# A two-layer mixture-of-LoRA kernel: the second layer's corrections in two rounds of four tiles, with unit 1's P1 and P6 moved forward and unit 0's last product moved back

## The chip, the cores and the metric

One core of one Trainium2 chip. The metric is the device time of one execution in microseconds, as the median of several runs. The kernel before takes 72.73 us (three runs, 72.65 to 73.02).

## What is computed

Two layers follow each other on 1024 tokens of 512 features; the result is added to x. Each layer is a dense product plus a low-rank part of eight experts of rank 16, of which each token uses the two with the highest logits, weighted by a softmax over the two:

```python
base   = x @ W.T                       # second layer: + b
logits = x @ Wr.T                      # first layer: + 5 * one_hot(language id)
topw, topi = top_k(logits, 2)
gates  = sum(one_hot(topi) * softmax(topw)[..., None], axis=-2)
h      = einsum('btd,erd->bter', x, A)
out    = base + 2 * einsum('bter,bte,eor->bto', h, gates, B)
# whole: x + layer2(layer1(x))
```

All products carry fp32 accuracy: each operand is split into a high and a low part (fp32r), and a product is three matmuls, high*high, high*low and low*high (`product`, L495 to L499).

## The kernel before

The two dense matrices are first multiplied with each other (`a_done`, `b_done`), so that a token's final value is x times a combined 512x512 matrix M, plus the first layer's gated rows g0 (128 of them, `gt_h[0]`, `gt_l[0]`) times a 128-row matrix, plus the second layer's gated rows g1 times `b2`, plus bias. The product x M is done as a 2x2 block scheme with seven products, in the manner of Strassen and Winograd: sums S1 to S4 of x's blocks (`xs`) and T1 to T4 of M's blocks (`mt`) are formed on VectorE, and products P1 to P7 are made by `p1` to `p7`. Each is done once for unit 0 and once for unit 1, a unit being 128 of the 256 output columns of a block. One product is six matmuls of 128x512.

PSUM has 8 banks. P1, P6 and P7 of a unit gather in one bank (`BANK_C22[u]`), P5 and P3 in `BANK_C12[u]`, P2 in `BANK_C11[u]`, P4 in `BANK_C21[u]`. After P1, P5, P6 and P7, ScalarE copies the bank to SBUF (`copy_term`, L244), and POOL adds the copies onto the result (`add_term`, L190). P6 waits on P1's copy, P7 on P6's, P3 on P5's, because each goes on in the bank being copied. Counts of the semaphore `term_out` stand for the order of these copies; `TERMS` numbers them.

The order of each engine's work is written out by hand and runs in that order. After P7(0) TensorE does P2(0), then transposes the first layer's gated rows of both halves (`transposes`, L581; eight transposes into the banks of `BANK_T`), then P4(0). ScalarE casts each half to the high part (`hi_gated`, semaphore `g_hi`), VectorE subtracts to get the low part (`lo_gated`, `g_lo`).

The second layer's small products (128 rows of h, 8 logits) were made from x alone for eight tiles of 128 tokens (`small_sums`), and what the first layer's gated rows add to them is the corrections (L589): per tile one 128x272 and one 128x136 matmul into a bank of its own. VectorE adds both parts of the banks to `small`, giving `second` (L366, L367), and counts `corr_added`. The rounds are tiles 0 to 2, 3 to 5, 6 and 7, all in banks 2 to 4, so that round n + 1 waits for the adds of round n. Between the rounds TensorE has other work: P1(1) after round 0 (behind a wait on `g_lo` 2), `lora1(0)` and `lora1(1)` after round 1, `lora1(2)` and `lora1(3)` after round 2. `lora1(n)` (L568) adds the first layer's gated rows onto output n, `lora2(n)` the second layer's. Then come P5(1), P6(1), P3(1), P7(1), the transposes of the second layer's gated rows, and the last products.

On VectorE, `gates(1)` (L355) holds the adds, after the first pair a subtraction that makes `b2_l` (L371), then top-2, the exponential's result from ScalarE (`exponential`, L235) and the gating of `second` (L401), whose halves the transposes wait for. In the last stage `finish` (L412) adds bias and result to each bank.

Of the kernel before, what the change touches and what calls it, by code (L numbers as in the profile page):

```python
# [4 lines left out]
P = 128  # L5
# [7 lines left out]
HALVES = 2  # L13
# [30 lines left out]
TERMS = {"P1": 0, "P5": 1, "P6": 2, "P7": 3}  # L44
# [3 lines left out]
BANK_C22, BANK_C12, BANK_C11, BANK_C21 = (5, 1), (6, 2), (7, 3), (0, 4)  # L48
BANK_T = (3, 1, 3, 4)

BANK_CORR = 2
CORRECTIONS = [(0, 3), (3, 6), (6, 8)]
# [12 lines left out]
def adaln_ffn(nc: bass.Bass, s1_d, xt_d, m1_d, m2b_d, b2_d, bias_d, ids_d, out_d):  # L65
# [6 lines left out]
    with ExitStack() as ctx:  # L72
# [90 lines left out]

        def sync_program(sp):

            for n, (k, a, b) in enumerate(S1_LOADS):
                sp.dma_start(s1[:, k, a:b], s1_d[k, :, a:b]).then_inc(in_s1[n], 16)
            sp.dma_start(m2b, m2b_d).then_inc(in_m2b, 16)
            sp.dma_start(m1[:], m1_d).then_inc(in_m1, 16)
            sp.dma_start(ids[:], ids_d).then_inc(in_ids, 16)  # L170
            for h in range(HALVES):
                sp.dma_start(xt[:, h], xt_d[h]).then_inc(in_x[h], 16)
            sp.dma_start(b2[:], b2_d).then_inc(in_b2, 16)
            sp.dma_start(bias[:], bias_d).then_inc(in_bias, 16)
            for n, (_, h, j, _, a, b) in enumerate(FINALS):
                if n < LAST_TWO:
                    sp.wait_ge(z_out, n + 1)
                else:
                    sp.wait_ge(z_out_a, n - LAST_TWO + 1)
                sp.dma_start(out_d[h, j, :, a:b], result[:, h, j, a:b]).then_inc(stored, 16)  # L180
            sp.wait_ge(stored, 16 * len(FINALS))

        def gpsimd_program(pool):
# [6 lines left out]
            def add_term(u, term, h, j):  # L190
                n = 4 * u + TERMS[term]
                pool.wait_ge(term_out, n + 1)
                nc.gpsimd.tensor_tensor(result[:, h, j, :], result[:, h, j, :], terms[:, n, :],  # L193
                                        ALU.add).then_inc(x_plus, 1)
# [13 lines left out]
            add_term(1, "P5", 1, 3)  # L208
            add_term(1, "P6", 0, 3)
            add_term(1, "P7", 1, 1)  # L210

        def scalar_program(act):
# [31 lines left out]
            def copy_term(u, term, bank):  # L244
                n = 4 * u + TERMS[term]
# [52 lines left out]
            copy_term(0, "P7", BANK_C22[0])  # L298
            hi_gated(0, 0)
            hi_gated(0, 1)  # L300
            copy_term(1, "P1", BANK_C22[1])
            copy_term(1, "P5", BANK_C12[1])
            exponential(1)
            copy_term(1, "P6", BANK_C22[1])
            copy_term(1, "P7", BANK_C22[1])
# [9 lines left out]
        def vector_program(dve):  # L315
# [39 lines left out]
            def gates(layer):  # L355
# [6 lines left out]
                else:  # L362
                    for n, (a, b) in enumerate(CORRECTIONS):
                        dve.wait_ge(corr_done, n + 1)
                        banks = ps[:, BANK_CORR:BANK_CORR + b - a, 0:2 * SM]
# [6 lines left out]
                    dve.wait_ge(corr_added, len(CORRECTIONS))  # L372
# [121 lines left out]
        def tensor_program(pe):  # L494
# [49 lines left out]
            def p6(u):  # L544
                pe.wait_ge(s_lo, 2)
                pe.wait_ge(t_lo, 2)
                pe.wait_ge(term_out, 4 * u + 1)
                block_product(BANK_C22[u], s_block(2), t_block(u, 2), False, True).then_inc(term_done, 1)

            def p7(u):  # L550
                pe.wait_ge(s_lo, 3)
                pe.wait_ge(t_lo, 3)
                pe.wait_ge(term_out, 4 * u + 3)
                block_product(BANK_C22[u], s_block(3), t_block(u, 3), False, True).then_inc(term_done, 1)

            def p3(u):
                pe.wait_ge(s_lo, 4)
                pe.wait_ge(term_out, 4 * u + 2)
# [9 lines left out]
            def lora1(n):  # L568
                u, h, j, bank, a, b = FINALS[n]
                if bank == BANK_C22[u]:  # L570
                    pe.wait_ge(term_out, 4 * u + 4)
# [17 lines left out]
            def corrections(n):  # L589

                a, b = CORRECTIONS[n]
                for i in range(a, b):
                    h, c = i // TILES, (i % TILES) * P
                    bank = BANK_CORR + i - a
# [61 lines left out]
            p2(0)  # L656
# [4 lines left out]
            p4(0, BANK_C21[0])  # L661
# [4 lines left out]
            pe.wait_ge(g_lo, 2)  # L666
            p1(1)
# [3 lines left out]
            lora1(1)  # L671
            pe.wait_ge(corr_added, 2)
            corrections(2)
            lora1(2)
            lora1(3)
            pe.wait_ge(corr_added, 3)
            p5(1)
            p6(1)
            p3(1)
            p7(1)  # L680
            transposes(1, 0)
            transposes(1, 1)
            lora1(4)
# [58 lines left out]
```

## Time and profile before

| what | value |
|---|---|
| median of three runs | 72.73 us (72.65 to 73.02) |
| the profiled execution | 72.34 us, its span 71.0 us |
| TensorE matmul busy | 68.0 us (96%), 398 matmuls |
| weight loads busy | 59.5 us (84%) |
| VectorE / ScalarE / POOL busy | 51.0 / 33.0 / 10.9 us |
| the chain that ended last | TensorE 96%, ScalarE 1% |
| granted TensorE clock | full speed in every slice |

All rows come from the one profiled execution. PE is TensorE's matmuls, PEld its weight loads (which overlap the matmuls), DVE is VectorE, ACT ScalarE, POOL GpSimd. A matmul's record lasts longer than its share of the engine, since matmuls are pipelined; the distance from one start to the next is what it costs. In the names, `cw`, `xt`, `mt`, `s`, `zb` and `m2b` are operands of the products (`m2b_h`, `m2b_l` hold the first layer's gated rows at this stage), `ps` is PSUM.

### The profile page before, as it was taken

What the parts mean: (1) busy time and instruction counts of PE and PEld (TensorE: products, weight loads), DVE (VectorE), ACT (ScalarE), POOL (GpSimd) and SP (SyncE); (2) the same over time, 40 slices, a digit from 0 to 9 for tenths busy, and PEclk for the clock granted to TensorE, in tenths of its full rate; (3) what the DMA queues carried; (4) which work ended last, traced back from release to release, by engine and by line L of the source; (5) the groups of instructions that cost most, each with busy time, mean ns of one, the idle gap of its engine ahead of it and who ended that gap; (6) DMA issues with size and microseconds to landing.
All of it is one profiled execution on the core that took longest, in us unless ns stands there. A gap on an engine that the chain in (4) does not pass through costs nothing.

```text
span 71.0 us, 1111 instructions
## 1 busy us (share of the span) xinstructions
PE 68.0 (96%) x398; PEld 59.5 (84%) x398; DVE 51.0 (72%) x127; ACT 33.0 (46%) x60; POOL 10.9 (15%) x15
## 2 busy tenths in 40 slices
PE   5999999999999999999999999999999999999970
PEld 2369999999999999999878878877788787888950
DVE  0074399669999999999999863695988533079930
ACT  5266584689989992694545036030033080000050
POOL 4000000000000000000000029960000499300000
PEclk9999999999999999999999999999999999999999
DMA  0999999991000000000000000000000000008877
GB/s 7 303 280 354 371 422 415 434 364 34 0 0 0 5 0 0 0 0 0 0 0 9 0 0 0 0 0 5 0 0 0 0 9 0 0 0 307 330 292 253
DMA packets 3173, 7.45 MB, mean 105 GB/s; under 512 B 608, under 2 KB 992, under 8 KB 2912
## 3 DMA queue, kind: packets, MB, share of 16 engines
q1 hardware_dynamic: 3168, 7.38, 27.9%
q8 instruction: 3, 0.05, 0.3%
q14 instruction: 2, 0.02, 0.1%
HBM read 5.28 MB, written 2.10 MB: 104 GB/s over the span
## 4 chain that ended last, share of the span: by engine, by line
PE 96%; ACT 1%; issue 0%
PE ps L497 25%; PE ps L499 25%; PE ps L498 25%; PE ps L604 4%; PE ps L620 4%; PE ps L621 4%; PE ps L617 4%; PE ps L585 2%; PE ps L595 2%; PE ps L612 1%; PE ps L597 1%; ACT xt L312 1%
## 5 line engine op out<-in xcount | busy, mean ns | idle before, releaser
L193 POOL TENSOR_TENSOR xt<-xt,s 128x512 f32<-128x512 f32 x8 | 10.1, 1294 | 49.6 <-DVE gated L401 49.6
L326 DVE TENSOR_TENSOR s_l<-s,s_h 128x1024 fp32r<-128x1024 f32 (+6 forms) x12 | 10.2, 869 | 6.4 <-ACT s_h L252 6.4
L248 ACT COPY s<-ps 128x512 f32<-128x512 f32 x8 | 4.7, 587 | 15.1 <-PE ps L499 15.1
L497 PE MATMUL ps<-cw,xt_h 128*128 128x272 f32 x32 | 9.3, 289 | 0.0
L498 PE MATMUL ps<-cw,xt_h 128*128 128x272 f32 x32 | 9.2, 288 | 0.0
L499 PE MATMUL ps<-cw,xt_l 128*128 128x272 f32 x32 | 9.2, 287 | 0.0
L416 DVE SCALAR_TENSOR_TENSOR xt<-ps,bias,xt 128x512 f32<-128x512 f32 x7 | 4.9, 748 | 3.4 <-PE ps L499 3.4
L252 ACT CAST s_h<-s 128x256 fp32r<-128x256 f32 (+5 forms) x8 | 4.7, 621 | 3.7 <-DMA s<-in_s 3.7
L498 PEld LDWEIGHTS ps<-cw,xt_h 128*128 128x128 f32 x32 | 6.0, 189 | 0.0
L499 PEld LDWEIGHTS ps<-cw,xt_l 128*128 128x128 f32 x32 | 6.0, 188 | 0.0
L497 PEld LDWEIGHTS ps<-cw,xt_h 128*128 128x128 f32 x32 | 6.0, 188 | 0.0
L498 PE MATMUL ps<-m2b_l,s_h 128*128 128x256 f32 x20 | 5.6, 281 | 0.0
L497 PE MATMUL ps<-m2b_h,s_h 128*128 128x256 f32 x20 | 5.6, 281 | 0.0
L499 PE MATMUL ps<-m2b_h,s_l 128*128 128x256 f32 x20 | 5.6, 279 | 0.0
L312 ACT ACTIVATE xt<-ps,bias 128x256 f32<-128x256 f32 x2 | 0.9, 474 | 9.9 <-PE ps L499 9.9
L225 ACT CAST s_h<-s 128x1024 fp32r<-128x1024 f32 x4 | 4.2, 1059 | 1.9 <-DVE s L332 1.9
L620 PE MATMUL ps<-s_l,s_h 128*128 128x392 f32 x14 | 4.8, 342 | 0.0
L326 DVE TENSOR_TENSOR xt_l<-xt,xt_h 128x1024 fp32r<-128x1024 f32 x4 | 4.8, 1218 | 0.0
L621 PE MATMUL ps<-s_h,s_l 128*128 128x392 f32 x14 | 4.8, 341 | 0.0
L499 PE MATMUL ps<-s_h,mt_l 128*128 128x512 f32 x12 | 4.7, 395 | 0.0
L497 PE MATMUL ps<-s_h,mt_h 128*128 128x512 f32 x12 | 4.7, 393 | 0.0
L498 PE MATMUL ps<-s_l,mt_h 128*128 128x512 f32 x12 | 4.7, 391 | 0.0
(122 smaller groups left out, 171.1 us busy)
## 6 DMA issues: line engine op xcount, KB each, us to landing
xt<-in_xt SPq DMA_DIRECT2D x2, 1024.0 KB, 9.7
out<-xt SPq DMA_DIRECT2D x7, 256.0 KB, 2.0
s<-in_s SPq DMA_DIRECT2D x2, 516.0 KB, 5.7
m2b<-in_m2b SPq DMA_DIRECT2D x1, 512.0 KB, 6.8
s<-in_s SPq DMA_DIRECT2D x1, 324.0 KB, 3.9
m<-in_m SPq DMA_DIRECT2D x1, 272.0 KB, 7.0
s<-in_s SPq DMA_DIRECT2D x1, 260.0 KB, 2.7
s<-in_s SPq DMA_DIRECT2D x1, 256.0 KB, 2.9
```

The lines of the kernel that those rows point to most:

```text
L193: nc.gpsimd.tensor_tensor(result[:, h, j, :], result[:, h, j, :], terms[:, n, :], ALU.add).then_inc(x_plus, 1)
L225: nc.scalar.copy(xs_h[:, n - 1], xs[:, n - 1]).then_inc(s_hi, 1)
L248: nc.scalar.copy(terms[:, n, :], ps[:, bank, :]).then_inc(term_out, 1)
L252: nc.scalar.copy(s1_h[:, k, a:b], s1[:, k, a:b]).then_inc(s1_hi, 1)
L326: return nc.vector.tensor_tensor(out, whole, hi.bitcast(f32), ALU.subtract)
L416: nc.vector.scalar_tensor_tensor(result[:, h, j, a:b], ps[:, bank, a:b], bias[:, j:j + 1], result[:, h, j, a:b], ALU.add, ALU.add).then_in ...
L497: nc.tensor.matmul(out, lhs[0], rhs[0], start=start, stop=False, skip_group_check=again)
L498: nc.tensor.matmul(out, lhs[0], rhs[1], start=False, stop=False, skip_group_check=again)
L499: return nc.tensor.matmul(out, lhs[1], rhs[0], start=False, stop=stop, skip_group_check=again)
L604: nc.tensor.matmul(ps[:, BANK_B[4], :], ones[0], ones[1], start=True, stop=True)
L620: nc.tensor.matmul(ps[:, d, 0:RA], weight(k, d)[0], m2a(k)[1], start=False, stop=False)
L621: nc.tensor.matmul(ps[:, d, 0:RA], weight(k, d)[1], m2a(k)[0], start=False, stop=False)
```

## The change

The corrections are done in two rounds of four tiles (a half each) in banks 1 to 4. To free the banks, unit 1's P1, P6 and P7 gather in bank 0 instead of 1, unit 0's P4 goes to bank 1 instead of 0, and the second transposed half of layer one to bank 4 instead of 1; the fourth tile of round 0 therefore waits for `g_lo` 2. TensorE's order becomes: P7(0), P1(1), transposes, P2(0), round 0, P6(1), round 1, lora1(0), lora1(1), P7(1), P4(0) (behind a wait for the adds of round 1), lora1(2), lora1(3), P5(1), transposes, P3(1), lora1(4), and so on as before. ScalarE's copies and POOL's additions of unit 1 follow in the order P1, P6, P7, P5; P1's copy goes ahead of the casts of the first layer's gated rows, and the exponential of the second layer stands between the copies of P6 and P7.

```diff
--- before.py
+++ after.py
@@ -41,15 +41,15 @@
 
 
 
-TERMS = {"P1": 0, "P5": 1, "P6": 2, "P7": 3}
+
+TERMS = ({"P1": 0, "P5": 1, "P6": 2, "P7": 3}, {"P1": 4, "P6": 5, "P7": 6, "P5": 7})
 
 BANK_B = (5, 6, 0, 1, 7)
 BANK_SMALL = (2, 3, 4)
-BANK_C22, BANK_C12, BANK_C11, BANK_C21 = (5, 1), (6, 2), (7, 3), (0, 4)
-BANK_T = (3, 1, 3, 4)
-
-BANK_CORR = 2
-CORRECTIONS = [(0, 3), (3, 6), (6, 8)]
+BANK_C22, BANK_C12, BANK_C11, BANK_C21 = (5, 0), (6, 2), (7, 3), (1, 4)
+BANK_T = (3, 4, 3, 4)
+
+BANK_CORR = (1, 2, 3, 4)
 BANK_LAST = 5
 Q = HT // 2
 
@@ -161,6 +161,9 @@
         stored = sem("stored")
         dve_step = sem("dve_step")
 
+        def term(u, name):
+            return TERMS[u][name]
+
         def sync_program(sp):
 
             for n, (k, a, b) in enumerate(S1_LOADS):
@@ -187,8 +190,8 @@
             nc.gpsimd.affine_select(out=ident[:], in_=ident[:], compare_op=ALU.not_equal, fill=1.0, base=0,
                                     pattern=[[-1, P]], channel_multiplier=1).then_inc(ident_set, 1)
 
-            def add_term(u, term, h, j):
-                n = 4 * u + TERMS[term]
+            def add_term(u, name, h, j):
+                n = term(u, name)
                 pool.wait_ge(term_out, n + 1)
                 nc.gpsimd.tensor_tensor(result[:, h, j, :], result[:, h, j, :], terms[:, n, :],
                                         ALU.add).then_inc(x_plus, 1)
@@ -205,9 +208,9 @@
             add_term(0, "P7", 1, 0)
             pool.wait_ge(gated_done, 4)
             add_term(1, "P1", 0, 1)
-            add_term(1, "P5", 1, 3)
             add_term(1, "P6", 0, 3)
             add_term(1, "P7", 1, 1)
+            add_term(1, "P5", 1, 3)
 
         def scalar_program(act):
 
@@ -241,8 +244,8 @@
                 act.wait_ge(tr_done, n + 1)
                 nc.scalar.copy(gt_h[layer][:, h, :], ps[:, BANK_T[n], :]).then_inc(g_hi, 1)
 
-            def copy_term(u, term, bank):
-                n = 4 * u + TERMS[term]
+            def copy_term(u, name, bank):
+                n = term(u, name)
                 act.wait_ge(s_lo, n // 2 + 1)
                 act.wait_ge(term_done, n + 1)
                 nc.scalar.copy(terms[:, n, :], ps[:, bank, :]).then_inc(term_out, 1)
@@ -296,13 +299,13 @@
             copy_term(0, "P6", BANK_C22[0])
             exponential(0)
             copy_term(0, "P7", BANK_C22[0])
+            copy_term(1, "P1", BANK_C22[1])
             hi_gated(0, 0)
             hi_gated(0, 1)
-            copy_term(1, "P1", BANK_C22[1])
+            copy_term(1, "P6", BANK_C22[1])
+            exponential(1)
+            copy_term(1, "P7", BANK_C22[1])
             copy_term(1, "P5", BANK_C12[1])
-            exponential(1)
-            copy_term(1, "P6", BANK_C22[1])
-            copy_term(1, "P7", BANK_C22[1])
             hi_gated(1, 0)
             hi_gated(1, 1)
             act.wait_ge(in_bias, 16)
@@ -360,16 +363,17 @@
                                                         ALU.mult, ALU.add))
                     rows, scores = small[:, :, 0:ER], logit
                 else:
-                    for n, (a, b) in enumerate(CORRECTIONS):
+                    for n in range(HALVES):
+                        a, b = TILES * n, TILES * (n + 1)
                         dve.wait_ge(corr_done, n + 1)
-                        banks = ps[:, BANK_CORR:BANK_CORR + b - a, 0:2 * SM]
+                        banks = ps[:, BANK_CORR[0]:BANK_CORR[-1] + 1, 0:2 * SM]
                         then(add(second[:, a:b, :], banks[:, :, 0:SM], small[:, a:b, SM:2 * SM]))
                         add(second[:, a:b, :], banks[:, :, SM:2 * SM], second[:, a:b, :]).then_inc(corr_added, 1)
                         if n == 0:
                             dve.wait_ge(in_b2, 16)
                             dve.wait_ge(b2_hi, 1)
                             lo(b2_l[:], b2[:], b2_h[:]).then_inc(b2_lo, 1)
-                    dve.wait_ge(corr_added, len(CORRECTIONS))
+                    dve.wait_ge(corr_added, HALVES)
                     rows, scores = second[:, :, 0:ER], second[:, :, ER:SM]
                 for i in range(NB):
                     last = nc.vector.max(top[:, i, :], scores[:, i, :])
@@ -544,18 +548,18 @@
             def p6(u):
                 pe.wait_ge(s_lo, 2)
                 pe.wait_ge(t_lo, 2)
-                pe.wait_ge(term_out, 4 * u + 1)
+                pe.wait_ge(term_out, term(u, "P1") + 1)
                 block_product(BANK_C22[u], s_block(2), t_block(u, 2), False, True).then_inc(term_done, 1)
 
             def p7(u):
                 pe.wait_ge(s_lo, 3)
                 pe.wait_ge(t_lo, 3)
-                pe.wait_ge(term_out, 4 * u + 3)
+                pe.wait_ge(term_out, term(u, "P6") + 1)
                 block_product(BANK_C22[u], s_block(3), t_block(u, 3), False, True).then_inc(term_done, 1)
 
             def p3(u):
                 pe.wait_ge(s_lo, 4)
-                pe.wait_ge(term_out, 4 * u + 2)
+                pe.wait_ge(term_out, term(u, "P5") + 1)
                 block_product(BANK_C12[u], s_block(4), m22_block(u), False, False)
 
             def p2(u):
@@ -568,7 +572,7 @@
             def lora1(n):
                 u, h, j, bank, a, b = FINALS[n]
                 if bank == BANK_C22[u]:
-                    pe.wait_ge(term_out, 4 * u + 4)
+                    pe.wait_ge(term_out, term(u, "P7") + 1)
                 rows = [t[:, KC, C0 + j * P:C0 + (j + 1) * P] for t in (cw_h, cw_l)] if j < 2 else \
                        [t[:, 2, (j - 2) * P:(j - 1) * P] for t in (zb_h, zb_l)]
                 product(ps[:, bank, a:b], rows, [t[0][:, h, a:b] for t in (gt_h, gt_l)], False, False, True)
@@ -586,12 +590,12 @@
                                                ident[:])
                 last.then_inc(tr_done, 1)
 
-            def corrections(n):
-
-                a, b = CORRECTIONS[n]
-                for i in range(a, b):
-                    h, c = i // TILES, (i % TILES) * P
-                    bank = BANK_CORR + i - a
+            def corrections(h):
+
+                for i in range(TILES):
+                    c, bank = i * P, BANK_CORR[i]
+                    if h == 0 and bank == BANK_T[1]:
+                        pe.wait_ge(g_lo, 2)
                     nc.tensor.matmul(ps[:, bank, 0:2 * SM].rearrange("p (s c) -> p s c", s=2), gt_h[0][:, h, c:c + P],
                                      cw[:, :, KC, SM:2 * SM], start=True, stop=False, skip_group_check=True)
                     last = nc.tensor.matmul(ps[:, bank, 0:SM], gt_l[0][:, h, c:c + P], cw_h[:, KC, SM:2 * SM],
@@ -653,33 +657,30 @@
             p6(0)
             p3(0)
             p7(0)
-            p2(0)
+            p1(1)
             pe.wait_ge(small_out, NB)
             pe.wait_ge(ident_set, 2)
             transposes(0, 0)
             transposes(0, 1)
-            p4(0, BANK_C21[0])
+            p2(0)
 
 
             pe.wait_ge(g_lo, 1)
             corrections(0)
-            pe.wait_ge(g_lo, 2)
-            p1(1)
+            p6(1)
             pe.wait_ge(corr_added, 1)
             corrections(1)
             lora1(0)
             lora1(1)
+            p7(1)
             pe.wait_ge(corr_added, 2)
-            corrections(2)
+            p4(0, BANK_C21[0])
             lora1(2)
             lora1(3)
-            pe.wait_ge(corr_added, 3)
             p5(1)
-            p6(1)
-            p3(1)
-            p7(1)
             transposes(1, 0)
             transposes(1, 1)
+            p3(1)
             lora1(4)
             lora1(6)
             pe.wait_ge(g_lo, 3)
```

## Rows read from the trace of the kernel before

**Rows 1.** Busy us of PE, PEld, DVE, ACT, POOL (instructions); clock, DMA share, GB/s
```profile
40.95:61.63 20.68, 20.68 (x108) 17.00 (x107) 12.44 (x46) 5.10 (x10) 10.05 (x8) 1.00 0.00 1
```

**Rows 2.** Waits, whole span: who waited for whom, us in total, times, longest
```profile
PEld ps L595 <- DVE second L329: 0.6, 2, 0.3
...
DVE den L391 <- ACT expd L237: 0.5, 1, 0.5
```

**Rows 3.** Timeline of TensorE's matmuls around the three rounds: start us, us, what
```profile
44.64 0.29 PE L595 MATMUL ps<-cw,m2b_h 128*128 128x272 f32 x1
...
45.31 0.44 PE L497 MATMUL ps<-xt_h,cw 128*128 128x512 f32 x1
45.59 0.40 PE L498 MATMUL ps<-xt_l,cw 128*128 128x512 f32 x1
...
46.52 0.40 PE L499 MATMUL ps<-xt_h,cw 128*128 128x512 f32 x1
46.76 0.39 PE L595 MATMUL ps<-cw,m2b_h 128*128 128x272 f32 x1
...
47.53 0.44 PE L497 MATMUL ps<-m2b_h,cw 128*128 128x512 f32 x1
...
48.74 0.40 PE L499 MATMUL ps<-m2b_h,zb_l 128*128 128x512 f32 x1
49.00 0.40 PE L595 MATMUL ps<-cw,m2b_h 128*128 128x272 f32 x1
...
49.54 0.44 PE L497 MATMUL ps<-m2b_h,cw 128*128 128x512 f32 x1
```

**Rows 4.** Timeline of the weight loads; in brackets idle time before and its releaser
```profile
43.14 0.19 PEld L497 LDWEIGHTS ps<-xt_h,mt_h 128*128 128x128 f32 x1
...
46.76 0.19 PEld L595 LDWEIGHTS ps<-cw,m2b_h 128*128 128x128 f32 x1 [0.28 <-DVE second L329]
...
49.00 0.19 PEld L595 LDWEIGHTS ps<-cw,m2b_h 128*128 128x128 f32 x1 [0.30 <-DVE second L329]
...
58.72 0.19 PEld L497 LDWEIGHTS ps<-xt_h,cw 128*128 128x128 f32 x1 [0.18 <-DVE g_l L326]
```

**Rows 5.** Timeline of VectorE, first layer's last casts to second layer's gating
```profile
43.70 1.29 DVE L326 TENSOR_TENSOR m2b_l<-ps,m2b_h 128x512 fp32r<-128x512 f32 x2 [1.71 <-ACT m2b_h L242]
45.51 0.58 DVE L329 TENSOR_TENSOR second<-ps,small 128x408 f32<-128x408 f32 x1 [0.52 <-PE ps L597]
46.13 0.58 DVE L329 TENSOR_TENSOR second<-ps,second 128x408 f32<-128x408 f32 x1
46.62 1.22 DVE L326 TENSOR_TENSOR b_l<-b,b_h 128x512 fp32r<-128x512 f32 x1
...
50.22 0.44 DVE L329 TENSOR_TENSOR second<-ps,second 128x272 f32<-128x272 f32 x1
...
54.67 1.29 DVE L401 TENSOR_TENSOR gated<-second,gate 128x512 f32<-128x512 f32 x2
```

**Rows 6.** Groups of VectorE's adds by shape: count, busy us, mean ns, idle before
```profile
L329 DVE TENSOR_TENSOR second<-ps,second 128x408 f32<-128x408 f32 x2 | 1.2, 582 | 0.1
...
L329 DVE TENSOR_TENSOR second<-ps,small 128x272 f32<-128x272 f32 x1 | 0.4, 443 | 0.8 <-PE ps L597 0.8
```

**Rows 7.** Timeline of TensorE: transposes of unit 0, last product before unit 1's
```profile
42.37 1.04 PE L585 MATMUL ps<-ident,gated 128*128 128x128 f32 x8
...
56.31 0.39 PE L499 MATMUL ps<-s_h,mt_l 128*128 128x512 f32 x1
```

**Rows 8.** Timeline of ScalarE: casts of gated, copy of P7(1)
```profile
43.01 1.08 ACT L242 CAST m2b_h<-ps 128x512 fp32r<-128x512 f32 x2 [1.21 <-PE ps L585]
...
56.79 0.59 ACT L248 COPY s<-ps 128x512 f32<-128x512 f32 x1 [2.19 <-PE ps L499]
```

**Rows 9.** Timeline near the end: VectorE's first four finishes, then TensorE's last P4 half
```profile
62.64 2.77 DVE L416 SCALAR_TENSOR_TENSOR xt<-ps,bias,xt 128x512 f32<-128x512 f32 x4 [3.38 <-PE ps L499]
...
65.76 0.28 PE L497 MATMUL ps<-xt_h,mt_h 128*128 128x256 f32 x1
```

## What was predicted, before the changed kernel was run

> **What bounds the kernel now.** I read the busy time of each engine in the stretch that the change touches first, because a share over the whole span hides stages with different limits. From 40.95 to 61.63 us TensorE is busy 20.68 of 20.68 us, VectorE 12.44 and ScalarE 5.10, at a granted clock of 1.00, its upper level [rows 1]. So only TensorE's own time counts, and the change neither adds nor removes a product: it can act only through the time that TensorE loses to waits. The second view is the list of waits. TensorE's weight loads waited for VectorE's adds of `second` twice, 0.6 us in all [rows 2]; the reader should not book that as 0.6 us lost, since a weight load normally starts early, beside the product before it. The third view, TensorE's matmuls in order of time, shows the loss itself. Round 0 was not held: three tiles from 44.64 to the next product at 45.31, 0.67 us. Rounds 1 and 2 were: 46.76 to 47.53 is 0.77 us for three tiles, and 49.00 to 49.54 is 0.54 us for two, where two would take 0.67 - 0.24 = 0.43. The products before them would have made room at 46.52 + 0.235 = 46.755 and 48.74 + 0.235 = 48.975 [rows 3]. Held rounds therefore cost 0.005 + 0.10 and 0.025 + 0.11, together **0.24 us**.
>
> The weight loads give a rule for what a late release costs. At 58.72 a load was held for 0.18 us, its product would have started at 58.82, and nothing was lost [rows 4]; at 46.76 the load came 0.10 us later against its product and 0.10 us was lost. So the loss is the load's start minus (natural start of its matmul minus 0.10 us). A load starts some 0.05 us after the release: the add that began at 46.13 and took 0.58 ended at 46.71, the load went at 46.76 [rows 4, 5].
>
> **The rounds as such.** Eight tiles are corrected before and after, with the same two matmuls each. A tile costs about 0.24 us of TensorE, and of the first tile in a round 0.05 us moves behind the round (45.31 to 45.59 is 0.28 us where other products are 0.235 apart [rows 3]). Two rounds of four or three of 3, 3 and 2 are both 1.92 us: nothing is gained but the 0.24 us of holds.
>
> **What now covers the first round's adds.** Before, one product P1(1) lay between rounds 0 and 1; after, one product P6(1) does. The cover is the same six matmuls, about 1.39 us and the 0.05 from the round, but the adds are longer. One of 128x408 takes 582 ns, one of 128x272 443 [rows 6]: a slope near 1.0 ns per element, so 128x544 comes to 0.72 us, and the start-to-start step from 0.62 (45.51 to 46.13) to 0.76. Bounds for this form, which does not occur before: 0.58 (no more than three tiles) and 0.89 (two times the 272 form); I take 0.72 by the slope.
> The timetable: the product after the transposes is now P2(0) and ends near 44.66, P4(0)'s end being 44.64. Four tiles take 0.67 + 0.24 = 0.91, so P6(1) starts at 45.57 and would end at 47.01. The last correction matmul starts near 45.51; the adds began 0.27 us after the start of the last one before, hence 45.78, and end at 45.78 + 0.76 + 0.72 = 47.26. The load goes at 47.31 where 46.91 would have been free: **0.40 us lost**. The next product starts at 47.31 + 0.77 + 0.24 = 48.32.
>
> *The skill on this.* What the rows show: both held loads start after the release, and the loaded round is 0.10 us longer [rows 3, 4]. The Trainium skill, "TensorE: Matmul & The Clock Gate", Part 2, step 1, says that TensorE pulls a weight load ahead of matmuls in flight. Had that held across a wait too, this hold would be 0.30 and the whole sum 0.10 lower; the rows decide for 0.40.
> The Trainium skill, "Perfetto Trace Analysis", Optimizing Scalar/DVE Operations, speaks against this change: where VectorE is not saturated but causes bubbles elsewhere, splitting its instructions may finish work sooner. The same section says that grouping pays where the engine is saturated. VectorE's 12.44 busy us of 20.68 [rows 1] put this case under the first.
>
> **Second round.** The cover is now lora1(0), lora1(1) and P7(1), 2.8 us, for adds that end near 48.32 + 0.21 + 0.76 + 0.72 = 50.01. P4(0) wants their bank at about 51.15: no hold. The subtraction for `b2_l` stands between the two pairs of adds: 1.22 us from about 47.17 [rows 5] is over at 48.39, before round 1 has been multiplied (48.53), so it costs nothing; without that cover it would delay gates only.
>
> **The gates come earlier, and nobody on the path asks for them.** The last adds ended at 50.22 + 0.44 = 50.66 before and will end at 50.01. The exponential stands ahead of the copies of P7(1) and P5(1) now, so VectorE's wait of 0.5 us for it [rows 2] should go too. Gating, which ended at 54.67 + 1.29 = 55.96 [rows 5], ends near 54.9. Its readers, the transposes, started 0.235 us after the matmul of 56.31, at 56.54, unheld [rows 7] and would start at 55.33 in the new order: worth nothing to TensorE, and 0.5 us or more is left before they would be held. POOL's four adds start earlier as well; the last must wait for P5(1)'s copy, well ahead of their use.
>
> **Copies and casts on ScalarE.** P1(1)'s copy now goes ahead of the casts of gated unit 0. A copy starts 0.48 us after the start of its product's last matmul (56.31 and 56.79 [rows 7, 8]). That matmul starts at 42.14, as the transposes follow at 42.37, so the copy starts at 42.62. ScalarE starts the next operation 0.49 us after one of this size (two casts in 1.08 us, each 0.59 [rows 8]), so the cast goes at 43.11; the cast went at 43.01. The casts and the VectorE subtractions (first at 43.70, two in 1.29 us [rows 5]) shift by 0.10: the first ends at 44.49, load at 44.55, limit 44.66 - 0.10 = 44.56: no loss, with no margin. The second ends at 45.09; tile 3's load, behind the added wait for it, is due near 45.26. What is queued behind this wait is the whole of TensorE, and here it costs nothing unless the casts slip by 0.12 more. Bounds of this part: 0 and 0.10. I take 0.
>
> **P5(1) to P3(1).** Before, P6 lay between P5 and P3 and covered P5's copy. After, only the eight transposes do. From 48.32: two lora1 products 1.44, P7(1) 1.39, P4(0) 1.39, two lora1 1.40, P5(1) 1.39, so transposes start at 55.33. P5(1)'s last matmul starts at 55.10, its copy at 55.58, ends at 55.58 + 0.59 = 56.17, and P3(1)'s load goes at 56.22. After the transposes a load went 0.77 us behind the first one (42.37 to 43.14 [rows 4, 7]), here 56.10. **0.12 us lost**; bounds 0 (copy 0.12 earlier) and 0.25. The casts behind that copy start at 56.09 instead of the 55.97 that the transposes would allow, and P2(1), their reader, is 2.7 us away.
>
> **The end.** The last stage is unchanged and TensorE leads it: VectorE's first four finishes take 2.77 us from 62.64 and end at 65.41, and P4's half that needs their bank starts at 65.76 [rows 9]. Both shift together.
>
> **Sum.** 0.40 + 0.12 - 0.24 = +0.28 us. The profiled execution took 72.34 us (span 71.0, 1.34 around it); it becomes 72.62. The median of the runs shown is 72.73, 0.39 above that execution, and the forecast on it is **73.0 us**. About 0.5% (0.36 us) is what a measurement of this kernel can tell from no change.
>
> **Rivals.**
> (a) *The holds vanish.* Were the adds done before P6(1) ends, the kernel would win back all that is lost now: -0.24, 72.5 us. For it: one round fewer. Against it: they would need 0.40 us less than the slope gives, and even the 408 form, 0.58 instead of 0.72 twice, leaves 0.12 lost. Even this case is under 0.5%, since TensorE loses no more than 0.24 us there. A gain over 0.5% would need something that no row shows.
> (b) *The holds add up, slower by over 0.5%.* One mechanism: P1(1)'s copy delays the casts by 0.2 rather than 0.1, because the cast waits for the copy's full 0.59 us and not for its 0.49. Round 0 is then held by 0.1, TensorE's whole queue with it: +0.38, 73.1 us. It decides from 0.08 us above my sum. For it: my margin at 44.56 is 0.01. Against it: on ScalarE one operation follows the next after 0.49 us.
> (c) *Part of the hold is hidden.* If loads are pulled past the wait or P5's copy is in time, the sum is 0.16 to 0.18: 72.9 us, still within 0.5%.
> (d) *The gates were late before.* If TensorE had in fact waited for gating, over 1 us would be won. TensorE's transposes began on their natural beat [rows 7].
>
> **Chances.** The forecast with (c): 0.58. (b) and other slips of its size: 0.34. (a): 0.06, within 0.5%. (d), the only gain beyond it: 0.02. So faster 0.02, same 0.64, slower 0.34. The range: the low end is (a) with the spread of medians, 72.6; the high end takes the upper bounds (0.10 at round 0, 0.13 more at P3) on top of the forecast, 73.24, and the spread between runs (72.65 to 73.02), to 73.4.
>
> **What would show it.** Right: a weight load of round 1 that waits about 0.5 us for `second`, its matmul about 0.3 us after P6(1)'s natural end; adds of 128x544 near 0.72 us; a wait of P3(1)'s first load for ScalarE's copy; no wait of VectorE for the exponential; transposes unheld. Wrong: a free round 1, a P3 load on its beat, a hold at tile 3 of round 0, or transposes held by gating.

## The result, and the profile of the changed kernel

The changed kernel takes 73.23 us (median of 22 runs), the kernel before, run beside it, 73.01. The two medians lie 0.22 us apart. The ratio of the two kernels, taken from all these runs, is 1.0052, with a 95% interval from 1.0027 to 1.0077; on 73.01 us that is slower by 0.38 us (0.20 to 0.56). The profiled execution takes 72.75 us, its span 71.4, against 72.34 and 71.0.

Two executions of one kernel differ by more than the effect, as the runs of before range from 72.35 to 73.42 us. In the profiles this spread lies ahead of the change: the first product behind P7(0) starts at 40.95 us in the profile of before, at 41.02 in that of after, and anywhere from 41.3 to 42.05 in the profiles of the experiments below. So I measure one **stretch**, from the start of that product to the start of the first lora2 product. It holds the same matmuls in all kernels here. It is 20.68 us before (40.95 to 61.63) and 20.99 after: +0.31 us. From its end to the start of the last matmul it is 6.84 us before and 6.88 after. These 0.04 us go with the new order, as the nine kernels in the new order all have 6.88 and the two in the old order 6.84; no load is held there, and why the matmuls are a little further apart is open.

The stretch in the changed kernel, busy us by engine as in [rows 1]:

```profile
41.02:62.01 20.99, 20.86 (x108) 17.11 (x107) 11.68 (x44) 5.10 (x10) 10.03 (x8) 1.00 0.01 1
```

TensorE is no longer busy in all of it (20.86 of 20.99), and VectorE has less to do (11.68 for 12.44), for the most part because the subtraction for `b2_l` takes 0.70 us instead of 1.22. From the list of waits of the changed kernel, which answers to [rows 2]:

```profile
ACT expd L240 <- DVE diff L384: 3.1, 1, 3.1
...
PEld ps L599 <- DVE second L332: 0.6, 1, 0.6
...
PEld ps L599 <- DVE m2b_l L329: 0.2, 1, 0.2
PEld ps L501 <- issue: 0.2, 1, 0.2
```

VectorE's wait for the exponential is gone; ScalarE now waits for VectorE instead. TensorE's waits for `second` are one instead of two, of the same 0.6 us in all, and two small ones are new: one at round 0, for the low part of the gated rows, and one of P3(1), which the list puts down to "issue", so that its cause has to be found otherwise. What each costs is seen in TensorE's matmuls in order of time [rows 3, 7]:

```profile
44.65 0.33 PE L599 MATMUL ps<-cw,m2b_h 128*128 128x272 f32 x1
...
46.82 0.39 PE L503 MATMUL ps<-s_h,mt_l 128*128 128x512 f32 x1
47.34 0.39 PE L599 MATMUL ps<-cw,m2b_h 128*128 128x272 f32 x1
...
48.34 0.45 PE L501 MATMUL ps<-m2b_h,cw 128*128 128x512 f32 x1
...
55.15 0.39 PE L503 MATMUL ps<-s_h,mt_l 128*128 128x512 f32 x1
55.38 1.03 PE L589 MATMUL ps<-ident,gated 128*128 128x128 f32 x8
56.36 0.47 PE L501 MATMUL ps<-s_h,zb_h 128*128 128x512 f32 x1
56.66 0.40 PE L502 MATMUL ps<-s_l,zb_h 128*128 128x512 f32 x1
```

and in its weight loads [rows 4]:

```profile
44.59 0.19 PEld L599 LDWEIGHTS ps<-cw,m2b_h 128*128 128x128 f32 x1 [0.20 <-DVE m2b_l L329]
...
47.34 0.19 PEld L599 LDWEIGHTS ps<-cw,m2b_h 128*128 128x128 f32 x1 [0.56 <-DVE second L332]
...
55.15 1.03 PEld L589 LDWEIGHTS ps<-ident,gated 128*128 128x128 f32 x8
56.33 0.19 PEld L501 LDWEIGHTS ps<-s_h,zb_h 128*128 128x128 f32 x1 [0.15 <-issue]
```

By the rule of the prediction (the load's start minus the natural start of its matmul less 0.10 us) round 0 loses 0.04 us, as its load starts at 44.59 and its natural start is 44.65, where P2(0) has made room; round 1 loses 47.34 - (46.82 + 0.23 - 0.10) = 0.39; and P3(1), whose load would have come 0.77 us behind the first transpose, at 56.15, has its second matmul at 56.66 where 56.49 was due: 0.17 (an unheld second matmul comes 1.11 us behind the first transpose: 42.37 and 43.48 before). Together 0.60 us.

VectorE's adds, the subtraction for `b2_l` and the gating of the changed kernel, in order of time [rows 5, 6]:

```profile
45.80 0.72 DVE L332 TENSOR_TENSOR second<-ps,small 128x544 f32<-128x544 f32 x1 [0.67 <-PE ps L601]
46.56 0.72 DVE L332 TENSOR_TENSOR second<-ps,second 128x544 f32<-128x544 f32 x1
47.20 0.70 DVE L329 TENSOR_TENSOR b_l<-b,b_h 128x512 fp32r<-128x512 f32 x1
...
49.30 0.72 DVE L332 TENSOR_TENSOR second<-ps,second 128x544 f32<-128x544 f32 x1
...
53.60 1.29 DVE L405 TENSOR_TENSOR gated<-second,gate 128x512 f32<-128x512 f32 x2
```

and ScalarE's first cast, exponential, copy of P5(1) and last casts [rows 8]:

```profile
43.15 1.08 ACT L245 CAST m2b_h<-ps 128x512 fp32r<-128x512 f32 x2
...
50.94 0.21 ACT L240 ACTIVATE expd<-diff 128x8 f32<-128x8 f32 x1 [3.06 <-DVE diff L384]
...
55.63 0.59 ACT L251 COPY s<-ps 128x512 f32<-128x512 f32 x1 [3.61 <-PE ps L503]
56.11 1.08 ACT L245 CAST g_h<-ps 128x512 fp32r<-128x512 f32 x2
```

To be seen are the adds of 128x544 at 0.72 us each; their end at 46.56 + 0.72 = 47.28, 0.06 us ahead of the held load; and P5(1)'s copy, which ends at 55.63 + 0.59 = 56.22, 0.11 us ahead of P3(1)'s load.

### The profile page after: what moved, and what is told of

It is laid out like the page before. It is cut to its first block, busy times and chain, and to the rows that moved or that the text cites. A ratio compares the mean times of both kernels' runs of the same rounds, so it can differ in the third digit from the quotient of the medians.

```text
span 71.4 us, 1110 instructions
## 1 busy us (share of the span) xinstructions
PE 68.2 (95%) x398; PEld 59.6 (83%) x398; DVE 50.2 (70%) x125; ACT 32.9 (46%) x60; POOL 10.9 (15%) x15
## 4 chain that ended last, share of the span: by engine, by line
PE 88%; DMA 4%; DVE 2%; ACT 1%; SPq 1%; issue 0%
PE ps L501 24%; PE ps L503 24%; PE ps L502 24%; DMA s<-in_s 4%; PE ps L621 4%; PE ps L625 4%; PE ps L624 3%; PE ps L589 2%; PE ps L599 2%; DVE second L332 2%; PE ps L601 1%; ACT xt L315 1%; ACT s_h L255 1%; SPq L170 1%
```

## The experiments

The theory throughout is that TensorE's work is fixed and only loads held past their natural start cost time. Ratios are to the kernel before, run on the same chip. Diffs of the x kernels are against the changed kernel, if nothing else is said, and `...` stands for lines left out.

**More cover for round 0's adds (x_cover).**

```diff
             p6(1)
+            lora1(0)
             pe.wait_ge(corr_added, 1)
             corrections(1)
-            lora1(0)
             lora1(1)
```

> The changed kernel with lora1(0) moved ahead of round 1, so that P6(1) and lora1(0) cover the adds of round 0. Theory (holds): the changed kernel loses 0.38 us only because its adds of 128x544 outlast P6(1); with 0.70 us more cover the load of round 1 is not held, and the stretch from the first product behind P7(0) to the first lora2 product goes from 20.99 to about 20.61 us; ratio to before about 0.999 to 1.000. Rival (the four-bank round itself, or what moved with it, is slower wherever it stands): the stretch stays near 20.99 and the ratio near 1.005. What is left in the theory: 0.17 us at P3(1) and 0.04 at round 0.

Measured: the stretch is 20.60 us, ratio 0.9977 (0.9945 to 1.0010). TensorE's matmuls across the start of round 1:

```profile
48.29 0.40 PE L503 MATMUL ps<-m2b_h,cw 128*128 128x512 f32 x1
48.52 0.29 PE L599 MATMUL ps<-cw,m2b_h 128*128 128x272 f32 x1
```

0.23 us from one to the next is the natural beat. The whole 0.39 us was the wait of round 1 for the adds; the round in four banks costs nothing by itself.

**Another product behind the transposes (x_l6_first).**

```diff
             transposes(1, 1)
+            lora1(6)
             p3(1)
             lora1(4)
-            lora1(6)
```

> The changed kernel with lora1(6) moved ahead of P3(1), right behind the second transposes; it needs only P7(1)'s copy, long done. Theory (P3(1) waits for ScalarE's copy of P5(1), 0.17 us lost): the load behind the transposes goes on its beat, 0.77 us after the first transpose, the stretch falls from 20.99 to about 20.82, ratio to before about 1.003. Rival (the transposes slow whatever product follows them, or TensorE waited for the gating): the product behind the transposes still starts 0.98 us after the first of them, and the stretch stays at 20.99.

Measured: stretch 20.79 us, ratio 1.0004 (0.9964 to 1.0044); the runs alone can't tell 0.2 us, the trace does. Its weight loads:

```profile
55.79 1.03 PEld L589 LDWEIGHTS ps<-ident,gated 128*128 128x128 f32 x8
56.78 0.19 PEld L501 LDWEIGHTS ps<-m2b_h,zb_h 128*128 128x128 f32 x1
```

The product's load comes 0.99 us behind the first load of the transposes, as in the kernel before (56.31 and 57.30), instead of 1.18 in the changed kernel. The 0.2 us was P3(1)'s own wait and neither the transposes nor the gating.

**All three holds covered (x_both).** The two moves, and in ScalarE's order:

```diff
-            copy_term(1, "P1", BANK_C22[1])
             hi_gated(0, 0)
             hi_gated(0, 1)
+            copy_term(1, "P1", BANK_C22[1])
             copy_term(1, "P6", BANK_C22[1])
```

> Both moves together, and ScalarE's copy of P1(1) put behind the two casts of the gated rows. Theory: all three holds go (0.38, 0.17 and 0.04), the stretch is the work alone, 20.40 to 20.45 us against 20.68 before and 20.99 after; ratio to before 0.996 to 0.998. Rival (the holds move elsewhere, as the copy of P1(1) now comes later for P6(1), or the gates or casts become the bound): a new wait of TensorE appears and the stretch stays above 20.6.

Measured: 72.49 us, ratio 0.9936 (0.9904 to 0.9967), the stretch 20.37 us:

```profile
42.05:62.42 20.37, 20.37 (x108) 17.24 (x107) 11.72 (x44) 4.99 (x10) 10.06 (x8) 1.00 0.01 1
```

TensorE is busy in all of it and no load in it is held. This is faster than the kernel before by the ratio, and than both by the stretch: 0.31 us less than before and 0.62 less than after. How near the next limit is can be read from VectorE's last add and its gating:

```profile
50.59 0.72 DVE L332 TENSOR_TENSOR second<-ps,second 128x544 f32<-128x544 f32 x1
...
54.89 1.29 DVE L405 TENSOR_TENSOR gated<-second,gate 128x512 f32<-128x512 f32 x2
```

and from the weight loads of the transposes and of the product behind them:

```profile
55.74 1.03 PEld L589 LDWEIGHTS ps<-ident,gated 128*128 128x128 f32 x8
56.73 0.19 PEld L501 LDWEIGHTS ps<-m2b_h,zb_h 128*128 128x128 f32 x1
```

The gating is two operations of 0.69 us. The first ends at 55.58, and the load that needs it starts at 55.74. The second ends at 56.18, and the fifth transpose's load, the first that needs it, starts 0.55 us behind the first load, at 56.29. With the 0.05 us from a release to a load, 0.06 us is left: gates later than that would hold the transposes.

**The changed order with three rounds (x_three_rounds).** The rounds are (0, 3), (3, 6), (6, 8) in banks 2 to 4, with the banks of the transposes and the waits to match:

```diff
-BANK_T = (3, 4, 3, 4)
+BANK_T = (3, 1, 3, 4)
-BANK_CORR = (1, 2, 3, 4)
+BANK_CORR = (2, 3, 4)
+CORRECTIONS = [(0, 3), (3, 6), (6, 8)]
...
             p6(1)
+            pe.wait_ge(g_lo, 2)
             pe.wait_ge(corr_added, 1)
             corrections(1)
             lora1(0)
             lora1(1)
-            p7(1)
             pe.wait_ge(corr_added, 2)
+            corrections(2)
+            p7(1)
             p4(0, BANK_C21[0])
...
+            pe.wait_ge(corr_added, 3)
             p5(1)
```

> The order of the changed kernel, but rounds of three, three and two tiles in banks 2 to 4 as before, the third round behind lora1(1). Theory: the adds of 128x408 take 0.58 us instead of 0.72; rounds 1 and 2 are each held by about 0.10 to 0.13 as in the kernel before, P3(1) by 0.17 as in the changed one; the stretch is 20.80 to 20.87 us, the ratio to before 1.001 to 1.003. If merging the rounds was no part of the loss, the stretch stays at 20.99.

Measured: stretch 20.87 us, ratio 1.0038 (0.9996 to 1.0080). The weight loads of rounds 1 and 2 and of P3(1):

```profile
47.63 0.19 PEld L598 LDWEIGHTS ps<-cw,m2b_h 128*128 128x128 f32 x1 [0.34 <-issue]
...
49.86 0.19 PEld L598 LDWEIGHTS ps<-cw,m2b_h 128*128 128x128 f32 x1 [0.28 <-DVE second L333]
...
56.96 0.19 PEld L501 LDWEIGHTS ps<-s_h,zb_h 128*128 128x128 f32 x1
```

VectorE's last add of round 0:

```profile
46.94 0.58 DVE L333 TENSOR_TENSOR second<-ps,second 128x408 f32<-128x408 f32 x1
```

Round 1 loses 0.16 us where two rounds lose 0.39, round 2 0.11, P3(1) 0.18, round 0 0.04 as in the changed kernel: 0.49 in all, and 20.87 - 0.49 = 20.38. The rounds' own holds are 0.27 us in two against 0.39 in one. One thing was off: round 1's load comes 0.11 us behind the end of the adds (47.52) and not 0.05. In front of it stands a satisfied wait, for `g_lo` 2, and then the one that holds it, as `s_lo` stands ahead of the held wait of P3(1). The loads that came after 0.05 or 0.06 us have the held wait alone or first. So some 0.05 of the 0.27 is the added wait (the next experiment tests this reading), and merging accounts for 0.12 us as run and for 0.17 without the added wait. The ratio alone can't tell this kernel from the changed one.

**One wait instead of two in front of P3(1) (x_p3_one_wait).**

```diff
             def p3(u):
-                pe.wait_ge(s_lo, 4)
+                if u == 0:
+                    pe.wait_ge(s_lo, 4)
                 pe.wait_ge(term_out, term(u, "P5") + 1)
```

> The changed kernel without P3(1)'s wait for s_lo 4, which P3(0) has already done on the same engine; P3(1) then has one wait in front of it, for P5(1)'s copy, instead of two. In the traces so far a load behind one wait starts 0.05 to 0.06 us after the release and one behind two waits 0.11 us. Theory: the load goes 0.06 us behind the end of the copy and 0.12 us is lost instead of 0.17; the product starts 0.92 to 0.94 us after the first transpose instead of 0.98; the stretch is 20.94. Rival (a release by ScalarE reaches TensorE later than one by VectorE): the distance stays 0.11 us and the stretch 20.99.

Measured: stretch 20.94 us. Its weight loads of the transposes and of P3(1):

```profile
55.45 1.03 PEld L590 LDWEIGHTS ps<-ident,gated 128*128 128x128 f32 x8
56.57 0.19 PEld L501 LDWEIGHTS ps<-s_h,zb_h 128*128 128x128 f32 x1
```

ScalarE's copy of P5(1):

```profile
55.93 0.59 ACT L251 COPY s<-ps 128x512 f32<-128x512 f32 x1 [3.61 <-PE ps L503]
```

The copy ends at 56.52, the load goes at 56.57: 0.05 us, with 0.12 us lost (56.57 against 55.68 + 0.77). ScalarE's release is as quick as VectorE's; the other wait, satisfied long before, cost 0.05 us. The start of the matmul itself, which I expected 0.92 to 0.94 us behind the transposes' first, is 0.89: here the first matmul's start isn't where a hold is read, the load and the second matmul are. There is one execution of this kernel and no ratio.

**Smaller adds (x_split_adds).** Each round's adds are done in two pairs of tiles. The subtraction for `b2_l` stands behind the second pair of round 0, and the wait ahead of round 1 is replaced by one ahead of each pair:

```diff
-                    for n in range(HALVES):
-                        a, b = TILES * n, TILES * (n + 1)
+                    for n in range(2 * HALVES):
+                        a, b = 2 * n, 2 * (n + 1)
...
-                        if n == 0:
+                        if n == 1:
                             dve.wait_ge(in_b2, 16)
...
                     if h == 0 and bank == BANK_T[1]:
                         pe.wait_ge(g_lo, 2)
+                    if h == 1 and i % 2 == 0:
+                        pe.wait_ge(corr_added, 1 + i // 2)
...
-                last.then_inc(corr_done, 1)
+                    if i % 2 == 1:
+                        last.then_inc(corr_done, 1)
...
             p6(1)
-            pe.wait_ge(corr_added, 1)
             corrections(1)
```

> The changed kernel with the adds of each round in two pairs of tiles (128x272 instead of 128x544, eight adds instead of four), each released when its two tiles are multiplied, and round 1 waiting for each pair by itself. Theory: the first pair is added by the time P6(1) ends and the second 0.1 us or more before its bank is wanted, so round 1 is not held; the stretch falls from 20.99 to about 20.61, as with the longer cover; ratio to before 0.997 to 1.000. Rival (VectorE is slower as a whole with small adds and this comes back on TensorE): the gates end some 0.4 us later and TensorE waits at the transposes, the stretch stays above 20.8.

Measured: stretch 20.60 us, ratio 1.0005 (0.9964 to 1.0045). VectorE's adds of round 0 and what follows them:

```profile
46.15 0.44 DVE L332 TENSOR_TENSOR second<-ps,small 128x272 f32<-128x272 f32 x1 [0.19 <-PE ps L603]
46.62 0.44 DVE L332 TENSOR_TENSOR second<-ps,second 128x272 f32<-128x272 f32 x1
46.98 0.43 DVE L332 TENSOR_TENSOR second<-ps,small 128x272 f32<-128x272 f32 x1
47.45 0.44 DVE L332 TENSOR_TENSOR second<-ps,second 128x272 f32<-128x272 f32 x1
47.80 0.93 DVE L329 TENSOR_TENSOR b_l<-b,b_h 128x512 fp32r<-128x512 f32 x1
```

The first pair is free at 47.06, the second at 47.89, and no load of round 1 is held. Twice the instructions, each of 0.44 us, cost VectorE 0.26 us more in this round (46.15 to 47.89 is 1.74 us, where the changed kernel takes 1.48) and TensorE nothing. Nor do the gates come later, as the rival had it: the gating starts at 53.96, 12.11 us into the stretch, where it starts 12.58 in in the changed kernel, whose round 1 is held. The runs don't separate this kernel from before or from after; the trace does.

**The gates later (x_b2_late).** The subtraction for `b2_l` behind the second round's adds:

```diff
-                        if n == 0:
+                        if n == 1:
                             dve.wait_ge(in_b2, 16)
```

> The changed kernel with the subtraction that makes b2_l behind the second round's adds instead of between the rounds, which puts the second layer's gates 0.6 to 0.7 us later. Theory (the gates have 0.5 us or more to spare before the transposes): at most 0.05 us is lost, the stretch stays at 20.99 to 21.04. Rival (an earlier gating is what the order is worth): the transposes start later by about the delay, the stretch is 21.4 or more.

Measured: stretch 20.99 us, ratio 1.0068 (1.0031 to 1.0104), as the changed kernel's. VectorE's subtraction and gating in this kernel:

```profile
50.56 0.68 DVE L329 TENSOR_TENSOR b_l<-b,b_h 128x512 fp32r<-128x512 f32 x1
...
54.69 1.29 DVE L405 TENSOR_TENSOR gated<-second,gate 128x512 f32<-128x512 f32 x2
```

TensorE's transposes:

```profile
55.98 1.04 PE L589 MATMUL ps<-ident,gated 128*128 128x128 f32 x8
```

Gating starts 13.06 us into the stretch (54.69 less 41.63) instead of 12.58 (53.60 less 41.02), 0.48 us later, and the transposes start as far into it as ever (14.35 and 14.36). I had expected the gates 0.6 to 0.7 us later; the subtraction takes 0.68 us here.

So 0.48 us of what the change gains for the gates is worth nothing. That doesn't hold for all of it. The gating's second half ends at 54.89 in the changed kernel, and the fifth transpose's load starts at 55.70, so that it would be held if the gating ended after 55.65: 0.76 us is spare. (In x_three_rounds the first half ends at 55.78 and the transposes' load goes at 55.83, at the limit.) Before, the gating started 13.72 us into the stretch, 1.14 later than 12.58, and the transposes 15.59 in. They have moved forward by 1.23 us, and with the gates left in their old place they would be held for some 0.4 us. This is an estimate from these rows and was not run; x_three_both below shows such a hold.

**The kernel before with its cover moved (y_before_cover).** Against the kernel before:

```diff
             p1(1)
+            lora1(0)
             pe.wait_ge(corr_added, 1)
             corrections(1)
-            lora1(0)
             lora1(1)
+            lora1(2)
             pe.wait_ge(corr_added, 2)
             corrections(2)
-            lora1(2)
             lora1(3)
             pe.wait_ge(corr_added, 3)
             p5(1)
```

> The kernel before with lora1(0) moved between P1(1) and round 1 and lora1(2) between lora1(1) and round 2; lora1(3) stays last. Theory: both holds of the kernel before (0.24 us together) go, its stretch falls from 20.68 to about 20.44 us, ratio 0.996 to 0.998, with three rounds kept. Rival (three rounds carry a loss of their own, or the gates, which come some 0.4 us later here, hold the transposes): the stretch stays at 20.6 or above.

Measured: stretch 21.04 us, ratio 1.0060 (1.0024 to 1.0096), slower where I expected faster. Its held loads:

```profile
49.96 0.19 PEld L595 LDWEIGHTS ps<-cw,m2b_h 128*128 128x128 f32 x1 [0.28 <-DVE second L329]
...
51.66 0.19 PEld L497 LDWEIGHTS ps<-s_h,mt_h 128*128 128x128 f32 x1 [0.70 <-DVE second L329]
```

I had overlooked that P5(1) goes into bank 2 and waits for the third round's adds, which lora1(2) and lora1(3) had covered. Its load comes at 51.66 where 51.00 + 0.23 - 0.10 = 51.13 was free: 0.53 us. Round 1 is free now, round 2, with as much cover as before, still loses 0.10. Work moved ahead of one wait is taken from behind another.

**Three rounds with all holds covered (x_three_both).** x_three_rounds with lora1(6) and P1(1)'s copy placed as in x_both, and, against x_three_rounds:

```diff
             p6(1)
+            lora1(0)
             pe.wait_ge(g_lo, 2)
             pe.wait_ge(corr_added, 1)
             corrections(1)
-            lora1(0)
             lora1(1)
+            p7(1)
             pe.wait_ge(corr_added, 2)
             corrections(2)
-            p7(1)
             p4(0, BANK_C21[0])
```

> Three rounds (three, three and two tiles) in the order of the changed kernel, with all holds covered: P6(1) and lora1(0) ahead of round 1, lora1(1) and P7(1) ahead of round 2, P4(0), lora1(2) and lora1(3) ahead of the bank that P5(1) takes over, lora1(6) ahead of P3(1), the copy of P1(1) behind the casts. Theory (the number of rounds costs TensorE nothing, only uncovered waits do): the stretch is that of two rounds with all holds covered, 20.37 to 20.42 us, no load is held, ratio to before 0.995 to 0.998. Rival (each round costs something of its own): the stretch is 20.45 or more with no wait to see.

Measured: 74.04 us, ratio 1.0141 (1.0088 to 1.0194), the stretch 21.84 us. Up to the transposes the theory holds: no load is held, and from the start of the stretch to where they would have started is 13.95 us (41.55 to 55.50) where x_both takes 13.92, so a third round costs TensorE at most 0.03 us of its own. But the third round, covered by 2.1 us of products, ends late, and the gates with it. VectorE's last add and its gating:

```profile
51.95 0.44 DVE L333 TENSOR_TENSOR second<-ps,second 128x272 f32<-128x272 f32 x1
...
55.96 1.29 DVE L405 TENSOR_TENSOR gated<-second,gate 128x512 f32<-128x512 f32 x2
```

The first four weight loads of the transposes:

```profile
56.70 0.42 PEld L589 LDWEIGHTS ps<-ident,gated 128*128 128x128 f32 x4 [1.48 <-DVE gated L405]
```

The last add ends 10.84 us into the stretch (52.39), 1.58 later than in x_both (51.31, or 9.26), and the transposes wait 1.4 us for the gating. Here the gates bound the kernel. I had expected a stretch of 20.37 to 20.42 us with no load held, for I had counted holds of the rounds and no longer the chain behind them. It also shows what two rounds can be good for: covered, they leave the gates in time; three, covered in this order, don't.

## Why the prediction was right, and where it missed

The forecast was +0.28 us, 73.0 us on the median of before as it then stood, with the range 72.6 to 73.4; measured are 73.23 us, +0.31 in the stretch, +0.22 between medians and +0.38 (0.20 to 0.56) by the ratio. The sign and the mechanism were right, with two terms too small, named below. The absolute time says less than the difference: the median of before itself rose from 72.73 to 73.01 us with more runs, as much as the whole effect. Whether the loss is under 0.5%, which I had given the larger chance, or over it is not settled: the ratio, 0.52%, lies just over it, its interval (0.27% to 0.77%) on both sides, and the traces (0.31 + 0.04 us) just under. By its steps:

- *Only held loads cost time.* Shown to 0.05 us. The stretch less its holds is 20.35 to 20.39 us in eight kernels in the changed order and 20.4 in x_three_both, whatever was held.
- *The same work in both orders.* Nearly so. In the old order the stretch less its holds is 20.44 us before (20.68 - 0.24) and 20.41 in y_before_cover (21.04 - 0.63), a little more than in the new order. Around the first transposes, where nothing is held, the new order is quicker by some 0.03 us ahead of them (1.39 for 1.42) and 0.03 behind (2.24 for 2.27); after the stretch it is slower by 0.04. Why is open.
- *The holds before, 0.24 us.* Read from one trace by the same rule as all others here. No run took all holds out of the old order.
- *Round 1, 0.40 us.* Measured 0.39; adds of 128x544 taken at 0.72 us, measured 0.72. x_cover and x_split_adds remove all of it. The case that the holds vanish, (a), didn't come.
- *Weight loads.* Held loads go behind the release and 0.10 us of the load is then exposed: from 47.34 to the next product at 48.34 is 1.00 us, where four tiles of round 0 take 0.95, of which 0.04 is their own late load. The Trainium skill, "TensorE: Matmul & The Clock Gate", Part 2, step 1, has loads pulled ahead of matmuls in flight. The trace agrees for loads on their beat: in the changed kernel the load for the matmul at 46.82 starts at 46.59, beside the matmul of 46.58. Of the held loads none starts before its release in any trace here.
- *Splitting against grouping.* The Trainium skill, "Perfetto Trace Analysis", Optimizing Scalar/DVE Operations, holds that smaller instructions may end a bubble of another engine where VectorE isn't saturated. The trace of x_split_adds agrees: 0.39 us back.
- *Round 0's casts, taken at 0.* **This step missed by 0.04 us.** I had put the load at 44.55 and its limit at 44.56. With the 0.07 us off by which this profile enters the stretch later, the load went at 44.52 and the limit was 44.48. I had taken the 0.237 us per matmul that P2(0) has in its old place both for P1(1), which now stands there, and for P2(0) behind the transposes; both ran at 0.23. So the transposes came 0.03 earlier, which is why the casts slipped by 0.07 against before and not by 0.10, and P2(0) ended 0.08 earlier. The mechanism of case (b), a cast delayed by 0.2, didn't come.
- *P5(1) to P3(1), taken at 0.12.* **The other term that was mis-sized: it measured 0.17.** The copy's length and start were right. The release reached TensorE 0.11 us after the copy's end where I had taken 0.05 from a load with one wait in front of it; P3(1) has a satisfied one ahead of it. x_p3_one_wait shows 0.12.
- *The gates are earlier and it is worth nothing.* Shown by x_b2_late for 0.48 us of it. The slack I gave, 0.5 us or more, stands; it is 0.76. But the gates come 1.14 us earlier, and as the transposes do too, by 1.23, the order needs the rest.
- *The subtraction for b2_l, 1.22 us.* It took 0.70. As it was hidden either way, the sum doesn't change.

With both corrections my sum would have been 0.39 + 0.04 + 0.17 - 0.24 = 0.36 us, the bound itself. The stretch shows 0.31; the 0.05 between them is the work that I had taken as the same in both orders. That the forecast of 0.28 lies so near 0.31 is in part luck, for I missed 0.08 of holds one way and these 0.05 the other.

## What to carry to other kernels

Where one engine is busy throughout, write down for each of its waits when the release comes and when its load would have gone; the sum of these differences is what a reordering can win or lose, and here it gave the result within 0.1 us, with an effect of 0.3. Merging rounds makes each wait longer for the same cover, so compare the longer operation with the work that stands in front of the wait, and give the wait work from elsewhere before removing rounds. Then follow the work that was moved to what it covered before, and the chain behind the last round to its reader: the two expectations that failed outright (y_before_cover and x_three_both) came from leaving one of these out.

## What the runs showed of the hardware that I had not expected

- A wait that was satisfied long before and stands ahead of the one that holds a TensorE instruction costs about 0.05 us. For P3(1) one run shows this by taking the wait out; for round 1 of x_three_rounds it is the same reading, not tested by itself. The load comes 0.11 us behind the release with it (P3(1) in the changed kernel, round 1 in x_three_rounds) and 0.05 to 0.06 where the held wait is the only one (x_p3_one_wait and all other rounds). Satisfied waits behind the held one add nothing that shows: P5(1) in y_before_cover has two of them, and its load goes at 51.66, 0.05 us after the adds' end at 51.61.
- VectorE's subtraction of 128x512 with both inputs in SBUF is stretched by POOL's adds, and not by a share: in all ten kernels in which it starts before POOL's fourth add has ended, it ends 0.55 us behind the end of that add, however early it started. (Four of the ten start only some 0.15 us before that end and would end about there anyway; the others bear the reading.) Before, it starts at 46.62 and ends at 47.84, POOL's adds at 47.29; after, it starts at 47.20 and ends at 47.90, POOL's at 47.34. In x_split_adds it takes 0.93 us (to 48.73, POOL's adds to 48.18), and behind them, in x_b2_late, 0.68. That looks like waiting for POOL's add to end; no run isolates it. The adds of `second`, with one input in PSUM, take 0.58 us with and without POOL. POOL's adds before:

```profile
42.26 5.03 POOL L193 TENSOR_TENSOR xt<-xt,s 128x512 f32<-128x512 f32 x4 [40.88 <-DVE gated L401]
```

and after:

```profile
42.32 5.02 POOL L196 TENSOR_TENSOR xt<-xt,s 128x512 f32<-128x512 f32 x4 [40.94 <-DVE gated L405]
```
